# A transformer layer on one core: another order for probability copies, routing and value weighting

### What is the reference?

```python
h = tok(x)                      # table quantised to 8 bits, positions, layer norm
h = h + attention(layernorm(h)) # causal softmax, + 1e-9 on every probability
h = h + moe(layernorm(h))

scores = softmax(x @ router_w)
topk_w, topk_idx = top_k(scores, 6)
g, u = x @ w_gate[e], x @ w_up[e]
f_all = (silu(g) * u) @ w_down[e]
y = sum(picked * topk_w) + glu_mlp(x, ws_gate, ws_up, ws_down)
```

### Which lines change?

The transposed probabilities get five buffers instead of three. ScalarE copies steps 1, 2, 6 and 7 (before: 6 and 7), ahead of the exponentials of the slot, and VectorE the others, step 5 first in slot 7. The values of a whole sequence are weighted at once, in slots 6 and 10, instead of a half in each of slots 4, 6, 8 and 10. VectorE takes the maximum of the router's logits at the end of slot 6 ahead of the gating, and does the whole routing in slot 7 ahead of the gating of unit 1; one small copy in it becomes a maximum of two equal operands. The high and low parts of unit 8 move from slot 4 to slot 3; the high part of unit 0 goes ahead of the exponentials of slot 7. TensorE transposes `z2` at the end of slot 5 instead of ahead of the carried down product. VectorE writes the values ahead of the last part of the next group's embedding, and takes the second statistics ahead of the gating of unit 0.

```diff
-PTS = 3
+PTS = 5
+ACT_COPIES = (1, 2, 6, 7)
...
+        pT += [sb(f"pT{i}", [P, 4, SEQ])[:] for i in range(3, PTS)]
...
             if q >= PTS:
-                eng.wait_ge(pv_done, at(a, OCTS, (q - PTS) // 2 + 1))
+                eng.wait_ge(pv_done, at(a, OCTS, OCTS // GS))
# GpSimd
-                        if 1 <= n <= UNITS and not (t == 8 and e is not None):
+                        if 1 <= n <= UNITS and n - 1 != 8 and not (t == 8 and e is not None):
                             low_part(g, n - 1)
...
+                    if c is not None and t == 3:
+                        low_part(c, 8)
                     if p is not None and t == 3:
                         residual(p, odd)
# ScalarE
                                            bias=lmax[:, s:s + 1], accum_out=esum[:, s:s + 1]).then_inc(r_exp, 1)
+                        high_part(f, 0)
...
+                    if a is not None and t - 2 in ACT_COPIES:
+                        keep_pT(act.copy, act, a, t - 2)
                     if a is not None and t < STEPS:
                         exps(a, t)
-                    if a is not None and t in (8, 9):
-                        keep_pT(act.copy, act, a, t - 2)
...
+                    if c is not None and t == 3:
+                        high_part(c, 8)
...
-                        if 1 <= n <= UNITS:
+                        if 1 <= n <= UNITS and n - 1 not in (0, 8,):
                             high_part(g, n - 1)
# VectorE
-                dve.tensor_copy(top[:, :, TOP_K:8], strike[:]).then_inc(route, 1)
+                dve.tensor_tensor(top[:, :, TOP_K:8], strike[:], strike[:], ALU.max).then_inc(route, 1)
...
+                    if a is not None and t == 7:
+                        keep_pT(dve.tensor_copy, dve, a, 5)
                     if f is not None and t == 7:
-                        dve.wait_ge(l_done, at(f, 1, 1))
-                        dve.tensor_reduce(lmax[:], b_m[:, GT:2 * GT].rearrange("p (s n) -> p s n", s=GS)[:, :, 0:E],
-                                          AX.X, ALU.max, negate=True).then_inc(l_max, 1)
+                        route_softmax(f)
                     if a is not None and t < STEPS:
                         max_of(a, t)
...
-                    if a is not None and 2 <= t < 8:
+                    if a is not None and 2 <= t < 2 + STEPS and t != 7 and t - 2 not in ACT_COPIES:
                         keep_pT(dve.tensor_copy, dve, a, t - 2)
...
-                    if f is not None and t == 8:
-                        route_softmax(f)
+                    if f is not None and t == 7:
                         route_choose(f)
-                    if has_next(e) and t == 11:
-                        quantise(e + 1, 2)
...
+                    if has_next(e) and t == 11:
+                        quantise(e + 1, 2)
+                    if e is not None and t == 6:
+                        stat2(e)
+                    if f is not None and t == 6:
+                        dve.wait_ge(l_done, at(f, 1, 1))
+                        dve.tensor_reduce(lmax[:], b_m[:, GT:2 * GT].rearrange("p (s n) -> p s n", s=GS)[:, :, 0:E],
+                                          AX.X, ALU.max, negate=True).then_inc(l_max, 1)
                     for g, n in ffn_steps(t, f, c):
                         if n < UNITS:
                             gated(g, n)
...
-                    if e is not None and t == 6:
-                        stat2(e)
# TensorE
-                    if a is not None and 4 <= t < 4 + STEPS and t % 2 == 0:
-                        weigh_v(a, t // 2 - 2, p)
+                    if a is not None and t in (6, 10):
+                        for o in range(KT):
+                            weigh_v(a, (t - 6) // 2 + o, p)
...
-                        if t == 5:
-                            pe.wait_ge(z2_ready, at(f, GS, GS))
-                            pose(z2, b_m).then_inc(z2_posed, 1)
...
                         if n >= LAG:
                             down_of(g, n - LAG)
+                    if f is not None and t == 5:
+                        pe.wait_ge(z2_ready, at(f, GS, GS))
+                        pose(z2, b_m).then_inc(z2_posed, 1)
```

### Where does the old version spend its time?

The page is one execution under the profiler, slowest core; times in us unless marked ns, Lnnn a source line. Parts: engine busy times, 40 slices in busy tenths (PEclk is TensorE's granted clock), DMA queues, the critical chain, the costliest instruction groups (busy, mean ns, idle before and its releaser), DMA issues.

```text
span 3342.3 us, 72590 instructions
## 1 busy us (share of the span) xinstructions
PE 2767.3 (83%) x24834; PEld 2520.2 (75%) x24834; DVE 2394.1 (72%) x5565; ACT 1863.0 (56%) x7110; POOL 1604.7 (48%) x2326
## 2 busy tenths in 40 slices
PE   0006999899989998999899989998999898889998
PEld 0005888888888888888888888888888888888887
DVE  8986776777677767776777677767776776677764
ACT  1005666566656665666566656665666565666664
POOL 3014555555555555555555555555555554555443
PEclk9998999999999999999999999999999999999999
DMA  8745233323332333233323332333233323332330
GB/s 304 241 152 105 55 77 63 75 57 74 66 72 58 74 67 71 60 72 67 71 60 71 67 71 59 73 67 71 60 72 67 71 61 69 63 74 58 74 58 11
DMA packets 217165, 263.70 MB, mean 79 GB/s; under 512 B 16480, under 2 KB 205152, under 8 KB 216800
## 3 DMA queue, kind: packets, MB, share of 16 engines
q1 hardware_dynamic: 200864, 236.07, 32.8%
q0 software_dynamic: 6144, 16.79, 1.8%
q10 hardware_dynamic: 9792, 6.24, 0.7%
HBM read 175.14 MB, written 83.89 MB: 78 GB/s over the span
## 4 chain that ended last, share of the span: by engine, by line
PE 28%; DVE 24%; issue 15%; ACT 15%; POOL 10%; DMA 1%; POOLq 0%; SPq 0%; DVEq 0%; ACTq 0%
ACT early L516 7%; DVE late L738 4%; DVE nm L703 4%; PE b_g L900 4%; DVE late L690 3%; PE b_g L902 3%; PE b_g L901 3%; POOL late L368 3%; POOL late L419 3%; ACT late L534 3%; PE b_y L900 2%; PE b_ct L955 2%; ACT hh_hi L529 2%; DVE late L754 2%; PE b_m L991 2%
## 5 line engine op out<-in xcount | busy, mean ns | idle before, releaser
L516 ACT ACTIVATE early<-b_s,nm 128x128 f32<-128x128 f32 x2048 | 723.6, 365 | 355.5 <-DVE nm L703 351.1
L423 POOL TENSOR_TENSOR hh_lo<-late,hh_hi 128x256 fp32r<-128x256 f32 x640 | 478.1, 747 | 628.3 <-ACT hh_hi L529 628.1
L738 DVE SCALAR_TENSOR_TENSOR late<-late,b_g 128x256 f32<-128x256 f32 x640 | 267.8, 418 | 701.0 <-ACT late L534 700.9
L900 PE MATMUL b_g<-z2T_hi,gu_w_hi 128*128 128x256 f32 x2560 | 767.1, 300 | 0.0
L901 PE MATMUL b_g<-z2T_lo,gu_w_hi 128*128 128x256 f32 x2560 | 721.0, 282 | 0.0
L902 PE MATMUL b_g<-z2T_hi,gu_w_lo 128*128 128x256 f32 x2560 | 720.0, 281 | 0.0
L419 POOL TENSOR_TENSOR late<-late 128x256 f32<-128x256 f32 x512 | 381.9, 746 | 517.1 <-DVE late L754 297.8
L900 PEld LDWEIGHTS b_g<-z2T_hi,gu_w_hi 128*128 128x128 f32 x2560 | 482.8, 189 | 26.4 <-issue 24.8
L901 PEld LDWEIGHTS b_g<-z2T_lo,gu_w_hi 128*128 128x128 f32 x2560 | 483.8, 189 | 0.0
L902 PEld LDWEIGHTS b_g<-z2T_hi,gu_w_lo 128*128 128x128 f32 x2560 | 482.5, 188 | 0.0
L937 PE MATMUL b_pt<-ident_f,early 128*128 128x128 f32 x2048 | 312.9, 275 | 126.5 <-DVE late L282 75.6
(11 more groups left out here) (163 smaller groups left out, 6695.3 us busy)
## 6 DMA issues: line engine op xcount, KB each, us to landing
early<-in_table SPq DMA_DIRECT2D x58, 866.5 KB, 4.4
k_st<-k_rows SPq DMA_DIRECT2D x384, 128.0 KB, 4.8
q_st<-q_rows SPq DMA_DIRECT2D x192, 256.0 KB, 7.6
k_rows<-early SPq DMA_DIRECT2D x64, 512.0 KB, 2.9
q_rows<-qT SPq DMA_DIRECT2D x64, 512.0 KB
out<-late SPq DMA_DIRECT2D x64, 256.0 KB, 2.5
late<-in_table,gi POOLq DMA_INDIRECT x128, 3.0
late<-in_down ACTq DMA_DIRECT2D x1, 1024.0 KB, 12.9
```

What stands on the lines that cost most here:

```text
L423: pool.tensor_tensor(hh[1][:, u % HBUF, :], hw[:, u % 2, :], hh[0][:, u % HBUF, :].bitcast(F32), ALU.subtract).then_inc(h_lo, 1)
L516: act.activation(pr[:, q % PRS, j, :], b_s[q % 2][:, SEQ * j:SEQ * j + SEQ], ACT.Exp, bias=nm[:, q, j:j + 1], accum_out=sm[:, s, hd:hd + 1 ...
L738: dve.scalar_tensor_tensor(ga[:, u % 2, :], tn[:, u % 2, :], 1.0, b_g[u % 2][:, 0:GT], ALU.add, ALU.mult).then_inc(a_done, 1)
L900: pe.matmul(dst, lhs[0], rhs[0], start=start, stop=False, **kw)
```

### How long did it take before?

| | before |
|---|---|
| time, median of 3 runs | 3347.35 us |
| lowest and highest | 3345.62 and 3350.45 us |
| profiled execution | 3344.09 us |
| its span | 3342.3 us |
| PE (TensorE) busy | 2767.3 us (83%) |
| DVE (VectorE) busy | 2394.1 us (72%) |
| ACT (ScalarE) busy | 1863.0 us (56%) |
| POOL (GpSimd) busy | 1604.7 us (48%) |
| mean granted TensorE clock | 0.995 |

### What happened to the run time?

Run time went down by 5.1%.

The change takes the kernel from 3347.39 to 3178.84 us, both medians: 168.5 us less, a ratio of 0.9493 (95% interval 0.9477 to 0.951). The profiled execution has a span of 3177.2 us at a mean granted clock of 0.995, as before.

A forecast was written before the change was run, and what follows sets the result against it. TensorE's order was taken to bound the kernel, so only its waits could be won: 4.0 us a group removed, less what is given back, net 2.3 us over some 62 groups, 3347 - 143 = 3204 us; predicted 3205, range 3120 to 3290 us.

The forecast's parts named there:

- 4.0 us a step removed: TensorE's waits for routing weights, probability copies, z2 and values: together about 4.0 us a group to be removed.
- 1.7 us given back: New TensorE waits: 0.6 us for unit 1's gating, 0.5 us behind ScalarE's copy of step 6, 0.6 us elsewhere.
- The routing: VectorE, slot 7: routing ahead of unit 1's gating ends near 1515.2 instead of 1518.2, removing a 1.3 us wait.
- perhaps 0.6 us: Given back: gating of unit 1 ends about 1 us later and the third expert step needs its bank.
- the copy's own move: VectorE, slot 7: copying probabilities of step 5 first should remove the next transposition's 1.2 us wait.
- The copies: Step 5 copied first in slot 7 removes 1.2 us; copies 1 and 2 on ScalarE halve the others' 0.75 us.
- The 0.5 us for ScalarE's copy of step 6: Given back: the transposition after this copy, which stands behind exponentials and a tanh, waits perhaps 0.5 us.
- Weighting two pairs at once removes no multiplication: Value weighting on TensorE: the prediction said pairs remove no multiplication and counted no gain for them.
- The z2 step: TensorE: transposing z2 behind the carried down-projection hides some 0.6 of a 0.86 us wait.
- The values' step: Values written ahead of the statistics remove 0.5 of a 0.56 us wait of TensorE.
- The sum for the other side: ScalarE's copies and long routing stall TensorE 1.2 and 3 us more a group: about 3390 us; slower had chance 0.09.

### Why was the prediction right?

The forecast was 3205 us, 143 us less than before, from waits of TensorE alone: 4.0 us a step removed, 1.7 us given back. The time is 3178.84 us, 168.5 us less. The direction was right, and so was it that TensorE's order sets the time: a step went from 47.47 to 44.85 us. That only its waits could be won was not: of the 2.62 us, 1.65 us are waiting (4.68 to 3.03 us), less than the 2.3 us forecast, and 0.96 us are busy time (42.78 to 41.82 us), which the prediction had put at nothing.

**The main cause is the new place of the routing, with the second statistics moved ahead of it.** The transposition of the routing weights waited 1.33 us a step for the routing, which VectorE did behind the gating of unit 1; now the routing is done ahead of that gating and the wait is gone. These two moves alone took the kernel before from 3347 to 3205 us, 142 of the 168.5 us. With the routing alone put back into its late place in the changed kernel, that one became slower than the kernel before, 3381 us. How much of the 142 us the routing gives without the statistics was not measured.

**The routing was mis-sized, in the prediction's "perhaps 0.6 us" given back and in what it removed.** The prediction netted 0.7 us a step: 1.3 us of wait less 0.6 us for a later gating of unit 1, which the third expert step needs. Measured in the kernel before, with the statistics, it is 2.19 us a step (47.47 to 45.28). The 1.33 us went in full; the 0.6 us did not come (TensorE stands idle ahead of gate products for 1.3 us in 20 groups of the changed kernel, 0.07 us each, and not at all with these two moves alone); and 0.77 of the 1.20 us of wait for the copy of step 5 went with it, which the prediction had put down to the copy's own move. The trace shows why: VectorE now takes the statistics and the maximum of the logits while it waits for the tanh of unit 0, and reaches the copy 1.68 us behind the start of that unit's gating instead of 2.43 us. The two waits were also not separate terms of a sum: with the routing alone put back, no copy of step 5 is waited for, but the wait for the routing is 2.62 us, about as long as the 1.20 and 1.33 us together, and 1.07 us of busy time a step come on top, at a mean clock of 0.967 instead of 0.995.

**The copies were wrong in sign.** The prediction had them remove 1.6 us and give back 0.5 us. In the changed kernel, with the copies put back alone, the time is 3155 us, 23 us better. The 0.5 us for ScalarE's copy of step 6 was right (0.56 us measured). Not foreseen was the wait of 0.98 us in slot 5 for the low part of unit 8, which GpSimd makes right behind its part of the third normalisation. The copies moved to ScalarE end a wait of 0.62 us in slot 4, but TensorE then only comes to this one earlier: with the copies put back it is 0.19 us. That the one wait takes the other's place is read from the two traces: GpSimd takes 5.8 us from its weighting of unit 8 to the end of this low part in both, whatever TensorE does in slot 4. No run moved the low part by itself. And the sign hangs on the pairs: with the weighting in halves, the same move of the copies gains 21 us (3172 to 3151 us).

**"Weighting two pairs at once removes no multiplication" was taken for no effect.** It has two, of opposite sign. With the weighting put back into halves alone, busy time rises from 41.82 to 42.69 us a step and waiting falls from 3.03 to 1.71 us; the time is 3151 us, so the pairs cost 28 us. Of the 0.87 us, 0.26 us are in the weighting itself: four halves take 0.57 us each, two pairs 1.01 us each. About 0.36 us more are at the start of the two further groups: a group of weighting products (128*32 in the trace) starts 0.53 us in the median behind the start of the transposition ahead of it, a gate product (128*128) 0.35 us. The rest is not resolved here. The Trainium skill, "TensorEngine Tiling (Array Packing)", section Key Properties, says that changing the tiling mode drains TensorE, which would make fewer changes between 128*32 and 128*128 products cheaper; the fall of the busy time agrees with it, but no run here measures one change by itself.

**The z2 step came near its size by another way.** The prediction had the carried down product hide 0.6 us of wait. With z2 transposed first the time is 3205 us, 26 us or 0.45 us a step more, but waiting is the same (3.07 against 3.03 us). What differs is the clock: 0.979 against 0.995, with stretches at 0.50, in some steps, behind a wait of 2.4 us in one piece. The values' step was right: their wait of 0.56 us is gone in every kernel that has the new order; its time was not measured by itself.

**The sum for the other side was wrong.** The prediction said that stalls of 1.2 and 3 us more a group would turn the gain into 0.7 us lost and 3390 us; taken from 2.3 us, the two leave 1.9 us lost and about 3465 us. Neither stall came: the copy by ScalarE is waited for 0.56 us, and the gate products hardly at all.

So that the total came close is in part luck, since errors of both signs met: routing worth 1.5 us a step more than forecast, copies and pairs costs instead of a gain and nothing.

### What carries over to other kernels?

A wait at the bounding engine is worth finding on the engine that feeds it: moving small work ahead of a longer one that has to wait anyway ended two waits of TensorE at once. Waits that follow one another are not a sum: where the first ends alone, the second can grow by as much, as 1.20 and 1.33 us became one of 2.62 us with the routing late. Work that a bounding engine can do in a gap is worth more there than saved time elsewhere: gathering it into fewer, longer pieces cut TensorE's busy time by 0.87 us and opened 1.32 us of waits. The price of a part depends on what stands around it (the same copies gained 21 us with halves and cost 23 us with pairs), so a part is to be timed both alone and taken out.

### What did the runs show of the hardware?

How a wait is cut matters, not only its length. Waiting of about 3.05 us a step in pieces of at most 1 us in the mean (the longest 1.3 us) went with a mean granted clock of 0.995, and so did the 4.68 us of the kernel before, in pieces of at most 1.5 us in its steady part. The same 3.05 us with one piece of 2.4 us went with 0.979, and 5.10 us in all, one piece of it 2.6 us, with 0.967. Behind such a piece the clock stood at 0.50 of full, the lower of its two levels, 1.2 GHz against 2.4 GHz, for some 3 us, in some steps and not in others: with z2 transposed first, in 9 of 19 steps the 2 us behind the piece ran at full clock. In one of these, behind a wait of 2.41 us, products of 256 columns took their usual 0.28 us; in a slow one they took 0.42 us. The Trainium skill, "TensorE: Matmul & The Clock Gate", Part 1, gives these two states of the clock gate, and says that activity is what releases the lower one; the 0.50 and the 1.00 agree. Mean values such as 0.70 over 4 us are then mixtures of the two.
